# Gate logits without normalised rows: LayerNorm folded into the routing, the un-normalised rows sent to the experts

**Profile.** The page is one execution under the profiler, slowest core; times in us unless marked ns, Lnnn a source line. Parts: engine busy times, 40 slices in busy tenths (PEclk is TensorE's granted clock), DMA queues, the critical chain, the costliest instruction groups (busy, mean ns, idle before and its releaser), DMA issues.

```text
span 1086.9 us, 14552 instructions
## 1 busy us (share of the span) xinstructions
PE 941.7 (87%) x5599; PEld 808.8 (74%) x5599; DVE 481.7 (44%) x1211; ACT 317.8 (29%) x574; POOL 432.0 (40%) x454
## 2 busy tenths in 40 slices
PE   3897999999999999379999999999537149999994
PEld 3567988988999987237788888889523049999993
DVE  4577754645646530502000000000397417788783
ACT  1632212121222220561000000000365137666770
POOL 2503644444454444000566666666200712222323
PEclk9998999999999999689999999999659669999997
DMA  5136546264462636001676666533322562456410
GB/s 166 42 134 234 185 128 238 62 243 164 134 238 65 235 109 211 2 19 58 195 269 194 196 195 200 168 113 95 134 82 70 173 213 91 133 166 206 166 44 7
DMA packets 65937, 156.93 MB, mean 144 GB/s; under 512 B 10055, under 2 KB 41230, under 8 KB 64588
## 3 DMA queue, kind: packets, MB, share of 16 engines
q1 hardware_dynamic: 44300, 100.64, 26.4%
q0 software_dynamic: 20496, 54.30, 16.7%
q10 hardware_dynamic: 1072, 1.05, 0.3%
HBM read 99.16 MB, written 59.17 MB: 146 GB/s over the span
## 4 chain that ended last, share of the span: by engine, by line
PE 81%; DVE 7%; ACT 5%; issue 2%; DMA 2%; POOL 2%; POOLq 0%; SPq 0%; ACTq 0%; DVEq 0%
PE bank L718 33%; PE bank L748 12%; PE bank L694 9%; PE bank L912 8%; PE bank L897 8%; PE bank L681 4%; PE bank L667 4%; ACT X L1049 2%; DMA msgs<-hidden_rows,idx 1%; ACT X L1051 1%; POOL msgs L569 1%; POOL expert_rows L612 1%; DVE X L1393 1%; DVE st L1139 1%; PE bank L757 1%
## 5 line engine op out<-in xcount | busy, mean ns | idle before, releaser
L569 POOL DMA_INDIRECT msgs<-hidden_rows,idx x340 | 329.4, 969 | 353.6 <-PE bank L748 193.5
L718 PE MATMUL bank<-A,rows 128*128 128x280 f32 (+2 forms) x1600 | 412.8, 397 | 6.0 <-issue 5.5
L718 PEld LDWEIGHTS bank<-A,rows 128*128 128x128 f32 x1600 | 277.2, 193 | 54.3 <-issue 5.6
L748 PEld LDWEIGHTS bank<-fatS,msgs 128*128 128x128 f32 x1360 | 178.2, 193 | 17.6 <-issue 3.2
L1344 DVE BATCH_NORM_STATS2 bst<-X 128x6 f32<-128x280 f32 (+3 forms) x104 | 40.6, 407 | 302.8 <-ACT X L970 151.1
L748 PE MATMUL bank<-fatS,msgs 128*128 128x12 f32 x1360 | 164.4, 250 | 1.7 <-DMA msgs<-hidden_rows,idx 1.7
L960 ACT COPY A<-bank 128x500 f32<-128x500 f32 x106 | 60.9, 575 | 248.8 <-PE bank L694 248.8
L1221 DVE TENSOR_TENSOR work<-iota_f,work 128x512 f32<-128x512 f32 x106 | 73.3, 692 | 122.7 <-PE bank L694 121.0
L1223 DVE TENSOR_SCALAR work<-iota_f,work 128x125 f32<-128x125 f32 x421 | 116.4, 348 | 0.0
L694 PE MATMUL bank<-work 128*128 128x125 f32 x842 | 114.1, 279 | 0.0
L694 PEld LDWEIGHTS bank<-work 128*128 128x128 f32 x842 | 108.4, 193 | 6.0
(11 more groups left out here) (187 smaller groups left out, 1038.9 us busy)
## 6 DMA issues: line engine op xcount, KB each, us to landing
adj<-A SPq DMA_DIRECT2D x6, 3500.0 KB, 12.2
A<-adj SPq DMA_DIRECT2D x25, 700.0 KB, 4.3
work<-in_L_ffn_w SPq DMA_DIRECT2D x16, 1024.0 KB, 8.6
expert_rows<-fill SPq DMA_DIRECT2D x32, 257.0 KB
msgs<-hidden_rows,idx POOLq DMA_INDIRECT x340, 3.0
hidden_rows<-rows SPq DMA_DIRECT2D x6, 768.0 KB, 4.4
rows<-expert_rows SPq DMA_DIRECT2D x8, 516.0 KB, 3.9
rows<-expert_rows SPq DMA_DIRECT2D x8, 512.0 KB, 6.2
```

Of the source, the lines that this page charges most:

```text
L569: nc.gpsimd.indirect_dma_start(out=msgs[:, r, :], out_offset=None, in_=hw_dram, in_offset=bass.IndirectOffsetOnAxis(ap=idx[:, c:c + 1], ax ...
L718: mm = nc.tensor.matmul(bank[2 * (m % 2) + fo][:, 0:w], rows[:, hi, fo * P:(fo + 1) * P], A[b % 2][:, hi * w:(hi + 1) * w], start=(hi == 0 ...
L748: mm = nc.tensor.matmul(bank[EDGE_BANK][:, (fo * BUNCH + j) * FAT:(fo * BUNCH + j + 1) * FAT], msgs[:, c % MR, fo * P:(fo + 1) * P], fatS[ ...
```

**Timings so far.**

| | us |
|---|---|
| median of 3 runs | 1089.23 |
| lowest, highest | 1089.08, 1094.13 |
| the profiled execution's own time | 1089.07 |
| its span in the trace | 1086.9 |
| TensorE busy in it | 941.7 (87%) |
| VectorE busy | 481.7 (44%) |
| ScalarE busy | 317.8 (29%) |
| GpSimd busy | 432.0 (40%) |

**Reference program.**

```python
def hconv(h, src, dst, ew, w1, b1, w2, b2, g, b):
    h = relu(h @ w1 + b1)
    agg = segment_sum(ew[:, None] * h[src], dst)      # 53125 edges
    return relu(batchnorm(agg @ w2 + b2, g, b))

def gnn(x):                                           # x already layer-normalised
    h = relu(batchnorm(hconv(x, layer 1), bn1))
    h = batchnorm(hconv(h, layer 2), bn2)
    return relu(h + x)

def experts(h):                                       # h already layer-normalised
    probs = softmax(h @ gate_w + gate_b)
    idx = argmax(probs)                               # one of 8 experts
    pos = rank of the token among those of its expert # kept if pos < 489
    y = (relu(h @ w1[idx] + b1[idx]) @ w2[idx] + b2[idx]) * prob * kept
    return nan_to_num(y)

x1 = x + gnn(layernorm(x))
out = x1 + experts(layernorm(x1))
```

**Modification.** The logits are worked out from x1 = x + a, with a the activations in X: the gate weights multiply X and the stored normalised x (xres) directly, giving logits in row layout, and the LayerNorm (mean, deviation) of x1 is applied to the eight logits of a token on VectorE. No normalised x1 rows are made: the rows sent are x1, token number, probability, reciprocal deviation and shift (260 numbers instead of 514), and each expert normalises its 512 rows after loading, two of four tiles on ScalarE and two on VectorE, ahead of the transposes. The residual, ReLU, transposes back, additions and statistics go in seven pieces of 512 columns, interleaved on VectorE; the passes that apply the batch norms to X, and the statistics of the second batch norm of each layer, also go by the seven pieces (14 operations) instead of 13 (26 operations). The first part of the slots covers 16 tiles instead of 12. The expert rows have one buffer instead of two; the transposes for the next expert come after the first quarter of an expert's second matrix layer, instead of ahead of it. The load of xres is issued ahead of a wait instead of behind it.

```diff
-    ROW = 2 * D + 2
+    ROW = 2 * D + 4
+    SENT = ROW - D
...
-    SPLIT = 12
+    SPLIT = 16
+    PC = 512
...
+            return -(-min(tile * P, N) // PC)
+
+        CUTS = [(a, min(a + PC, N)) for a in range(0, N, PC)]
+        NC = len(CUTS)
...
             sp.wait_ge(pe_z, 2 * NB * H)
+            sp.dma_start(xres[:, :, :].rearrange("p h n -> p (h n)"), xn_dram).then_inc(xres_in, 16)
             sp.wait_ge(bvar_ready, 3)
             sp.dma_start(be2[:, 0, :], b2[0:1, :].partition_broadcast(P)).then_inc(be2_in[0], 16)
-            sp.dma_start(xres[:, :, :].rearrange("p h n -> p (h n)"), xn_dram).then_inc(xres_in, 16)
...
             sp.wait_ge(dispatched, 16 * TILES)
             sp.wait_ge(x1_stored, 16 * STORES)
-            sp.dma_start(erow[0], ebv[:, 0:ST, 0:D]).then_inc(erow_in[0], 16)
-            sp.dma_start(erest[0], ebv[:, 0:ST, D:]).then_inc(erest_in[0], 16)
+            sp.dma_start(erow, ebv[:, 0:ST, :]).then_inc(erow_in, 16)
+            sp.dma_start(erest[0], ebv[:, 0:ST, :]).then_inc(erest_in[0], 16)
 
             def next_expert(i, k, first, last):
 
                 if last:
                     return
-                if not first:
-                    sp.wait_ge(pe_in, i * 2 + k)
-                sp.dma_start(erow[1 - k], ebv[:, bass.ds(i * (2 * ST) + (k + 1) * ST, ST), 0:D]).then_inc(erow_in[1 - k], 16)
+                sp.wait_ge(enorm_a, i * 2 + (k + 1))
+                sp.wait_ge(enorm_v, i * 2 + (k + 1))
+                sp.dma_start(erow, ebv[:, bass.ds(i * (2 * ST) + (k + 1) * ST, ST), :]).then_inc(erow_in, 16)
...
-                    in_=rows[:, t, :], in_offset=None, bounds_check=NE * ESLOT - 1, oob_is_err=False,
+                    in_=rows[:, t, D:], in_offset=None, bounds_check=NE * ESLOT - 1, oob_is_err=False,
...
-            for j, (t, w) in enumerate(PAIRS):
-                pe.wait_ge(act_in, (NZ + blocks_to(t + w)) * H)
-                if j == 0:
-                    pe.wait_ge(z_out, 2 * NB * H)
+            pe.wait_ge(xres_in, 16)
+            pe.wait_ge(z_out, 2 * NB * H)
+            for t in range(TILES):
+                for h in range(H):
+                    nc.tensor.matmul(bank[XG_BANK][:, t * NE:(t + 1) * NE], xres[:, h, t * P:(t + 1) * P], gw[:, h, :],
+                                     start=(h == 0), stop=(h == H - 1))
+            for h in range(H):
+                mm = nc.tensor.matmul(bank[XG_BANK][:, TILES * NE:(TILES + 1) * NE], ones[:, :], gw[:, h, :],
+                                      start=(h == 0), stop=(h == H - 1))
+            mm.then_inc(pe_xgate, 1)
+
+            def back(j):
+
+                t, w = PAIRS[j]
+                pe.wait_ge(act_in, (NC + blocks_to(t + w)) * H)
                 if j >= 3:
                     pe.wait_ge(x1_ready, j - 2)
                 for k in range(w):
                         mm = nc.tensor.transpose(bank[BACK_BANKS[j % 3]][:, k * D + h * P:k * D + (h + 1) * P],
                                                  X[:, h, (t + k) * P:(t + k + 1) * P], ident[:, :])
                 mm.then_inc(pe_back, 1)
+                for k in range(w):
+                    for h in range(H):
+                        mm = nc.tensor.matmul(bank[LG_BANKS[t >= SPLIT]][:, (t + k) * NE:(t + k + 1) * NE],
+                                              X[:, h, (t + k) * P:(t + k + 1) * P], gw[:, h, :], start=(h == 0), stop=(h == H - 1))
+                if t + w in (SPLIT, TILES):
+                    mm.then_inc(pe_gate, 1)
...
-            def logits(b):
-
-                t0, t1 = 4 * b, min(4 * b + 4, TILES)
-                pe.wait_ge(tr_out, NP + t1 // 2 + t1 % 2)
-                if b:
-                    pe.wait_ge(lgT_done, b)
-                for h in range(H):
-                    mm = nc.tensor.matmul(bank[4][0:NE, 0:(t1 - t0) * P], gw[:, h, :], xn2T[:, h, t0 * P:t1 * P],
-                                          start=(h == 0), stop=(h == H - 1))
-                mm.then_inc(pe_lgT, 1)
-
-            def logits_back(b):
-
-                pe.wait_ge(lgT_done, b + 1)
-                if 4 * b == SPLIT:
-                    pe.wait_ge(x1_ready, NP)
-                for t in range(4 * b, min(4 * b + 4, TILES)):
-                    mm = nc.tensor.transpose(bank[2 + (t >= SPLIT)][:, t * NE:(t + 1) * NE], lgT[:, t * P:(t + 1) * P], ident[0:NE, 0:NE])
-                if t + 1 in (SPLIT, TILES):
-                    mm.then_inc(pe_gate, 1)
-
-
-
-            for j in range(2 * GBLOCKS + 3):
-                if j < NP:
-                    rows_to_T(1, j)
-                if j == 2 * (SPLIT // 4) + 4:
+                if p:
+                    pe.wait_ge(slots_ready, 1)
+                nc.tensor.matmul(bank[RANK_BANKS[0]][:, 0:n], upper[:, :], hots, start=True, stop=True)
+                nc.tensor.matmul(bank[RANK_BANKS[1]][:, 0:n], ones[:, :], hots, start=True, stop=True).then_inc(pe_rank, 1)
+
+            for j in range(NP):
...
+                if j == NP - 2:
                     rank_part(0)
-                b, odd = divmod(j - 3, 2)
-                if odd:
-                    if 0 <= b < GBLOCKS:
-                        logits_back(b)
-                elif 0 <= b < GBLOCKS:
-                    logits(b)
+                back(j)
...
+            def expert_in(count):
+
+                pe.wait_ge(enorm_a, count)
+                pe.wait_ge(enorm_v, count)
...
+                        mm = nc.tensor.transpose(bank[h][:, s * P:(s + 1) * P], enorm[:, s, h * P:(h + 1) * P], ident[:, :])
                 mm.then_inc(pe_in, 1)
...
-                if not last:
-                    expert_in(1 - k, i * 16 + 16 * (k + 1))
...
+                    if s == 0 and not last:
+                        expert_in(i * 2 + (k + 2))
...
-                    for n in range(NZ * H):
-                        j, fo = divmod(n, H)
-                        a = X[:, fo, START[j]:START[j + 1]]
-                        if k == 0:
-                            nc.scalar.activation(a, a, ACT.Relu, bias=bof[:, fo:fo + 1], scale=bsc[:, fo:fo + 1]).then_inc(y_out, 1)
-                        elif l == 0:
-                            nc.scalar.activation(a, a, ACT.Relu, bias=bof[:, fo:fo + 1], scale=bsc[:, fo:fo + 1]).then_inc(act_in, 1)
-                        else:
-                            act.wait_ge(res_mul, n + 1)
-                            nc.scalar.activation(a, a, ACT.Relu, bias=bof[:, fo:fo + 1]).then_inc(act_in, 1)
+                    for n in range(NC * H if k == 0 or l == 0 else 0):
+                        c, fo = divmod(n, H)
+                        a = X[:, fo, CUTS[c][0]:CUTS[c][1]]
+                        nc.scalar.activation(a, a, ACT.Relu, bias=bof[:, fo:fo + 1], scale=bsc[:, fo:fo + 1]).then_inc(act_in if k else y_out, 1)
+
+            def residual(c):
+                for fo in range(H):
+                    act.wait_ge(res_mul, c * H + fo + 1)
+                    a = X[:, fo, CUTS[c][0]:CUTS[c][1]]
+                    nc.scalar.activation(a, a, ACT.Relu, bias=bof[:, fo:fo + 1]).then_inc(act_in, 1)
...
+            for c in range(NC - 1):
+                residual(c)
+            part_sqrt(0)
+            exp_part(0)
+            nc.scalar.activation(dull[:, :], rows[:, 0, 2 * D + 2:2 * D + 3], ACT.Sqrt)
+            residual(NC - 1)
+            part_sqrt(1)
...
+            def expert_norm(count):
+
+                act.wait_ge(erow_in, count)
+                for s in range(ST // 2):
+                    c = nc.scalar.activation(enorm[:, s, :], erow[:, s, 0:D], ACT.Identity, bias=erow[:, s, D + 3:D + 4],
+                                             scale=erow[:, s, D + 2:D + 3])
+                c.then_inc(enorm_a, 1)
...
-                        for n in range(NZ * H):
-                            dve.wait_ge(y_out, l * NZ * H + n + 1)
-                            c = stats(*divmod(n, H))
+                        for n in range(NC * H):
+                            dve.wait_ge(y_out, l * NC * H + n + 1)
+                            j, fo = divmod(n, H)
+                            c = nc.vector.bn_stats(bst[:, fo, j, :], X[:, fo, CUTS[j][0]:CUTS[j][1]])
...
-            dve.wait_ge(coef_ready, 4)
-            dve.wait_ge(xres_in, 16)
-            for n in range(NZ * H):
-                j, fo = divmod(n, H)
-                a = X[:, fo, START[j]:START[j + 1]]
-                nc.vector.scalar_tensor_tensor(out=a, in0=a, scalar=bsc[:, fo:fo + 1], in1=xres[:, fo, START[j]:START[j + 1]],
-                                               op0=ALU.mult, op1=ALU.add).then_inc(res_mul, 1)
-            done = 0
-            for g, (a, b) in enumerate(XG):
-                for j in range(done, -(-b // 2)):
...
+            def gate_of_x():
+
+                n = TILES * NE
+                of_x = bank[XG_BANK][:, 0:n].rearrange("p (t e) -> p t e", e=NE)
+                gx, go = (v[:, :].rearrange("p (t e) -> p t e", e=NE) for v in (gate_x, gate_off))
+                dve.wait_ge(pe_xgate, 1)
```

(244 more changed lines are left out.)

43 lines of the change are left out of this document (20 added, 23 removed).

**Predicted.** GpSimd's sends, begun once the first sixteen slots are known, set the time: ending 15.5 us earlier, with 1.3 us put back and 5 us from the first layer, about 19 less, rounded to 18; 1071 us, range 1063 to 1081.

**After the run.** New time over old: 0.9961, so close to no change.

The changed kernel takes 1088.6 us (median of 20 runs, 1085.2 to 1091.35) against 1092.32 us for the kernel before (20 runs, 1089.08 to 1097.06): ratio 0.9961, 95% interval 0.9948 to 0.9974. That is 0.4% faster, 3.7 us, where 1071 us (1063 to 1081) was forecast. The profiled execution has a span of 1088.8 us, longer than the 1086.9 us of before, because single executions of either kernel differ by 6 to 8 us; so the two traces are compared stage by stage.

A forecast was written before the change was run, and what follows sets the result against it.

The forecast's parts named there:

- That GpSimd's 25 sends, 1.28 us each, fill the time from the first slots to the first expert's load: Between second layer and first expert: sends start once first slots are ready at 828 us and end at 860, against 875.8.
- About 33 us of VectorE work from the residual to the first slots: Ahead of the sends: about 9 us residual, 6 us adds, 7 us statistics and some 11 us gate arithmetic on VectorE.
- Three more microseconds for the late load of xres and the 52 matmuls behind it: Ahead of the first transpose: 3 us added because xres lands late and 52 small matmuls on it come first.
- Three microseconds from the activation pass of the second layer, five from the first layer: Activation passes: 14 wider operations instead of 26 save about 3 us ahead of the residual, about 5 in the first layer.
- 1.3 us more between the rows' landing and the first expert: Ahead of the first expert's transposes: the experts' normalisation puts about 1.3 us back.
- a stall of 3 us in each expert: Experts: one row buffer and normalisation stall TensorE about 3 us in each of seven; with late sends 1095 us; slower 0.05.

**Why the prediction was wrong.**

The main cause: the new multiplication of the residual's input xres by the gate weights, 52 matmuls with the column sums, stands in TensorE's queue ahead of the first transpose back and takes 22.35 us (782.93 to 805.29 us). VectorE, ready for the first addition, waited 17.18 us for it. With these matmuls cut to one tile of 25, and nothing else changed, the kernel took 1071.46 us, 1.9% below the kernel before instead of 0.4%. That this is the forecast's own number is chance: that kernel still has a loss in the experts that the forecast did not count, and lacks matmuls that it did.

The points of the forecast one by one:

- **That GpSimd's 25 sends, 1.28 us each, fill the time from the first slots to the first expert's load.** Right as a mechanism: the sends took 34.1 us before and after, though the rows shrank from 2056 to 1040 bytes, so the start of the first send is all that this stage can gain. The sum was 3 us short: it let the sends end 32 us after the first slots, 25 x 1.28, where it took 35 us in both kernels. The first send comes 0.9 us after the slots, and two of the 25 take 2.4 and 1.9 us instead of 1.0.
- **About 33 us of VectorE work from the residual to the first slots.** Right in size: with the matmuls on xres cut, that stretch took 33.6 us. It was not VectorE's work alone, though: VectorE waited 2.7 us of it for the transposes, and the chain of waits ran through TensorE, at half its clock, from 783.62 to 801.94 us.
- **Three more microseconds for the late load of xres and the 52 matmuls behind it.** This is the step that failed. The place in the queue was seen, the size was not: the stretch took 50.1 us in the changed kernel, 16.5 us more than without these matmuls. A nearer size could have been read from the trace of before, where 12-column float32 matmuls ran at either clock (chain of waits):

```profile
748.46 0.79 PE bank L748 x8
...
772.57 1.53 PE bank L748 x8
```

  A record takes 0.10 us in the first line, where the granted clock was 1.00, and 0.19 us in the second, where it was 0.50. Each float32 matmul is two records: the 50 on xres appear as x100. The clock granted before the transposes was 0.50, so an estimate from these rows is 104 x 0.19 = 20 us, near the 22.35 us measured (0.215 us a record), and not the few microseconds that 3 us of delay leave room for. By the same estimate they would have taken 10 us even at 0.10 us a record. The 8 streamed columns seem to cost little: in the changed kernel the transposes of the same stretch, which stream 128 columns on equal loads, took 0.24 us a record (0.95 us for four). What the two have in common is the load of a 128-column stationary operand, 333 ns in the trace for the small matmuls, partly overlapped; that this load sets the pace is read from these rows and was not tried by itself. The Trainium skill, page TensorE: Matmul & The Clock Gate, section LDWEIGHTS (loading the stationary operand), says that a load's time goes by the columns of the stationary operand. The trace of before agrees in direction, though not in proportion: at the full clock the 8 columns of the gate weights, stationary in the old form, loaded in 89 ns, and 128 columns in 192 ns.
- **Three microseconds from the activation pass of the second layer, five from the first layer.** Right in kind, and somewhat small for the first layer: the second layer's pass fell from 12.56 to 9.21 us and the time up to the residual by 3.8 us. The first layer's two passes fell from 12.55 and 12.54 to 9.21 us each, 6.7 us together; the stage that holds them was also 6.7 us shorter, but varies by 5 us between executions.
- **1.3 us more between the rows' landing and the first expert.** Right: 7.9 us became 9.3 us.
- **The experts' loop at its old pace; a stall of 3 us in each expert was named only as the way to a slower kernel.** It came out in between: an expert became 0.74 us longer on average and the loop 5.1 us, where the forecast put nothing. With the normalisation taken out and the transposes and splits put back in their old places, an expert took 23.03 us again and the kernel 1081.85 us.

So against about 18 us forecast, some 14 were lost on TensorE's queue (16.5 measured against 3 counted), 5 in the experts and 3 by the short sum for the sends, and the shorter passes gave 2 to 3 us more than counted. In the two traces these terms leave nothing of the gain; the medians keep 3.7 us of it, less than single executions differ by. With the matmuls on xres cut and the normalisation taken out together, the kernel took 1066.13 us, 2.4% below the kernel before. What was not tried is the complete kernel with the matmuls on xres behind the first transposes, with the gate weights as the stationary operand, or with an earlier load of xres, for which TensorE stood idle for 11.37 us. So how much of the 16 us a complete kernel can keep is open; behind the first transposes TensorE has little room, as the chain ran through it there even without these matmuls. Which part of the experts' 6 us is the normalisation itself and which the new order of transposes and splits was not separated either.

**What to carry to other kernels.**

Work that is "small" by its output can be long by its loads: cost a matmul by its records in the trace, at the clock granted in that stretch, and count the records: here a float32 matmul was two and a float32 transpose one. When work is put into an idle engine's queue, ask what stands behind it in the order: here TensorE was idle in the stage, but its input came so late that the 22 us ended 17 us after VectorE wanted the next item of the queue. A loop whose helper engine is busy for 8 tenths of its time, as VectorE was in the experts before, can pay when more operations enter the hand-over between the engines: 0.74 us an expert here.

**What the runs showed of the hardware.**

TensorE was busy without a break from 783 to 828 us with float32 matmuls of 8 columns on fresh 128-column stationary operands, then mixed with 128x128 transposes, and the granted clock was 0.50, 1.2 GHz, in every window. In the kernel before, with 512-column gate matmuls among the transposes of the same stage, it was 1.00, 2.4 GHz, from 820 to 832 us, with TensorE busy for 3.21 to 3.76 us of each 4. Nine wide matmuls ahead of the small ones brought it to 1.00 at 772 to 780 us, TensorE then idled for 2.9 us, and the clock was at 0.50 again from 784 us; the small matmuls took 22.28 us even so.
